# Second attention: value products in runs of eight units, with twelve buffers of exponentials

### What is the reference?

```python
def _L1_xattn_ref(x_1, x_2, Wq, bq, Wk, bk, Wv, bv):
    ...
    q = (x_1 @ Wq.T + bq).reshape(Bt, Tt, N_HEADS, HEAD_DIM).transpose(0, 2, 1, 3)
    k = (x_2 @ Wk.T + bk).reshape(Bt, -1, N_HEADS, HEAD_DIM).transpose(0, 2, 1, 3)
    v = (x_2 @ Wv.T + bv).reshape(Bt, -1, N_HEADS, HEAD_DIM).transpose(0, 2, 1, 3)
    scores = jnp.einsum('bhqd,bhkd->bhqk', q, k) * HEAD_DIM ** (-0.5)
    attn = jax.nn.softmax(scores, axis=-1)
    out = jnp.einsum('bhqk,bhkd->bhqd', attn, v)
    return out.transpose(0, 2, 1, 3).reshape(Bt, Tt, C)
...
x = x + _L1_xattn_ref(_layernorm(x, axis=-1), ctx_1024, ...)
```

### What was edited?

The plan of a chunk goes from seven tiles of three places to four runs. A run of eight units has four places of two score units and then one place of eight value units; a chunk has three such runs and one of four units. The side steps are dealt out anew over the places, in the same order, except that R comes after a place of scores and not after one of values. Four more buffers of exponentials are laid into two tensors that are free by then, so that an exponential waits for the value products of twelve units before and not of eight. The PSUM banks stay as they are: three for scores, two pairs for the side steps. The score units stay four ahead at a run's start.

```diff
         UNITS = CT * H1 // GH
-        SLOTS = 3
+        RUNS = (8, 8, 8, 4)
+        spare1 = (ctxT0[:].rearrange("p i m -> p (i m)"), ctxA[:].rearrange("p g c -> p (g c)"))
+
+        def pslot(g):
+
+            n = g % (PR + PMORE)
+            if n < PR:
+                return p1[:, n, :]
+            return spare1[(n - PR) // 2][:, (n - PR) % 2 * GH * P:((n - PR) % 2 + 1) * GH * P]
+
+        PMORE = 4
...
         PLAN1 = (
-            (("S8",), ("S9",), ("R",)),
-            (("S10",), ("S11",), ("S12",)),
-            (("S13",), ("S14",), ("S15",)),
-            (("S0",), ("S1",), ()),
-            (("M",), ("S2",), ("S3",)),
-            (("S4",), ("S5",), ()),
-            (("S6",), ("S7",), ()))
+            (("S8",), ("S9",), ("R",), ("S10",), ("S11",)),
+            (("S12",), ("S13",), ("S14",), ("S15",), ("S0",)),
+            (("S1",), ("M",), ("S2",), ("S3",), ("S4",)),
+            (("S5",), ("S6",), ("S7",)))
+        PLACES = tuple((r, k) for r in range(len(RUNS)) for k in range(RUNS[r] // 2 + 1))
...
-                                    p1[:, g % PR, i * P:(i + 1) * P],
+                                    pslot(g)[:, i * P:(i + 1) * P],
...
-                for t in range(CT):
-                    for k in range(SLOTS):
-                        if k < 2:
-                            for u in (4 * t + 2 * k + 4, 4 * t + 2 * k + 5):
...
-                        else:
-                            for u in range(4 * t, 4 * t + 4):
-                                values(c, u)
-                        for op in plan1(c, t, k):
-                            side(*op)
+                for r, k in PLACES:
+                    if k < RUNS[r] // 2:
+                        for u in (8 * r + 2 * k + 4, 8 * r + 2 * k + 5):
...
+                    else:
+                        for u in range(8 * r, 8 * r + RUNS[r]):
+                            values(c, u)
+                    for op in plan1(c, r, k):
+                        side(*op)
...
-                if some(g - PR + 1):
-                    act.wait_ge(S("pv1"), g - PR + 1)
-                act.activation(p1[:, g % PR, :], bank[ST1[g % 3]][:], ACT.Exp).then_inc(S("exp1"), 1)
+                if some(g - PR - PMORE + 1):
+                    act.wait_ge(S("pv1"), g - PR - PMORE + 1)
+                act.activation(pslot(g), bank[ST1[g % 3]][:], ACT.Exp).then_inc(S("exp1"), 1)
```

More of the change, by code:

```diff
@@ L1643, in build @@
         PRO1 = tuple(("S", 0, h) for h in range(H1)) + (("S", 1, 0), ("M", 0, 0)) + tuple(("S", 1, h) for h in range(1, SPLIT))
-        SMSEQ = PRO1 + tuple(op for c in range(NCH) for t in range(CT) for k in range(SLOTS) for op in plan1(c, t, k)) + (("R", NCH - 1, 0),)
+        SMSEQ = PRO1 + tuple(op for c in range(NCH) for t, k in PLACES for op in plan1(c, t, k)) + (("R", NCH - 1, 0),)
         SMPOS = {op: i for i, op in enumerate(SMSEQ)}
@@ L1891, in second_tensor @@
             for c in range(NCH):
-                for t in range(CT):
-                    for k in range(SLOTS):
-                        if k < 2:
-                            for u in (4 * t + 2 * k + 4, 4 * t + 2 * k + 5):
[L1896 to L1899, removed]
-                        else:
-                            for u in range(4 * t, 4 * t + 4):
-                                values(c, u)
-                        for op in plan1(c, t, k):
-                            side(*op)
+                for r, k in PLACES:
+                    if k < RUNS[r] // 2:
+                        for u in (8 * r + 2 * k + 4, 8 * r + 2 * k + 5):
+                            if u < UNITS:
+                                scores(c, u)
+                            elif c + 1 < NCH:
+                                scores(c + 1, u - UNITS)
+                    else:
[3 more added lines that the diff above has]
+                        side(*op)
             turn(NCH - 1)
@@ L2015, in second_scalar @@
             for c in range(NCH):
[L2016 to L2026, removed]
+                for r, k in PLACES:
+                    if k < RUNS[r] // 2:
+                        for u in (8 * r + 2 * k + 4, 8 * r + 2 * k + 5):
+                            if u < UNITS:
+                                softmax(c, u)
+                            elif c + 1 < NCH:
+                                softmax(c + 1, u - UNITS)
+                    for kind, d, h in plan1(c, r, k):
+                        if kind == "M":
+                            rows_of_maximum(d)
         moe0[0].close()
```

### Where does the old version spend its time?

The page is one execution under the profiler, slowest core; times in us unless marked ns, Lnnn a source line. Parts: engine busy times, 40 slices in busy tenths (PEclk is TensorE's granted clock), DMA queues, the critical chain, the costliest instruction groups (busy, mean ns, idle before and its releaser), DMA issues. The chain is left out here.

```text
span 1015.5 us, 22296 instructions
## 1 busy us (share of the span) xinstructions
PE 966.8 (95%) x8648; PEld 609.8 (60%) x8648; DVE 494.1 (49%) x1002; ACT 540.1 (53%) x1253; POOL 304.6 (30%) x435
## 2 busy tenths in 40 slices
PE   8999999999999999999998998899999999999987
PEld 5444544544554454555577995666666666666675
DVE  3223223232232332423255453578787887887526
ACT  2544545554454454545557632346666666666753
POOL 5443344353444344444503712711000000010000
PEclk9999999999999999999999999999999999999999
DMA  8456546626537544453210005967566777666200
GB/s 159 149 166 190 174 152 180 190 102 135 147 123 212 128 158 95 129 150 110 74 77 1 2 1 139 228 188 201 151 161 174 178 185 180 176 159 152 86 3 6
DMA packets 103656, 136.36 MB, mean 134 GB/s; under 512 B 64152, under 2 KB 85424, under 8 KB 100880
## 3 DMA queue, kind: packets, MB, share of 16 engines
q1 hardware_dynamic: 99856, 134.22, 48.3%
q10 hardware_dynamic: 3712, 0.92, 0.5%
HBM read 81.48 MB, written 53.07 MB: 132 GB/s over the span
## 5 line engine op out<-in xcount | busy, mean ns | idle before, releaser
L1926 DVE TENSOR_REDUCE mx<-bank 128x1 f32<-128x896 f32 x224 | 234.0, 1086 | 61.2 <-PE bank L1777 58.0
L1987 ACT ACTIVATE p<-bank 128x512 f32<-128x512 f32 x392 | 204.3, 601 | 101.4 <-PE bank L1820 101.2
L556 PE MATMUL bank<-Wv,ctxT 128*128 128x512 f32 (+1 forms) x336 | 151.4, 586 | 0.0
L1820 PE MATMUL bank<-qrows,krows 99*128 99x128 bf16 x1568 | 124.6, 220 | 9.3 <-ACT p L1987 4.6
L625 DVE CUSTOM_DVE_ANT_0 sc<-bank,pen 128x448 f32<-128x448 f32 x112 | 65.7, 620 | 129.4 <-issue 129.4
L1820 PEld LDWEIGHTS bank<-qrows,krows 99*128 99x128 bf16 x1568 | 99.2, 97 | 46.4 <-issue 13.1
L1777 PE MATMUL bank<-krows,qrows 96*128 96x512 bf16 x448 | 123.6, 357 | 3.4 <-DMA krows<-kscr 2.0
L438 POOL CAST kt<-kf 128x512 bf16<-128x512 f32 (+1 forms) x56 | 31.2, 558 | 266.9 <-ACT kf L718 266.9
L1833 PE MATMUL bank<-p,v 128*32 128x128 f32 x3136 | 107.1, 276 | 3.7 <-issue 3.0
L1833 PEld LDWEIGHTS bank<-p,v 128*32 128x32 f32 x3136 | 80.1, 109 | 36.7 <-ACT p L1987 30.4
L556 PEld LDWEIGHTS bank<-Wv,ctxT 128*128 128x128 f32 x336 | 60.0, 190 | 59.1 <-issue 54.5
(11 more groups left out here) (319 smaller groups left out, 1307.7 us busy)
## 6 DMA issues: line engine op xcount, KB each, us to landing
krows<-kscr SPq DMA_DIRECT2D x14, 1536.0 KB, 9.9
krows<-kscr SPq DMA_DIRECT2D x14, 1152.0 KB, 14.4
v<-vscr SPq DMA_DIRECT2D x14, 1004.5 KB, 12.5
vscr<-vpair SPq DMA_DIRECT2D x12, 1004.5 KB, 3.9
kscr<-kt SPq DMA_DIRECT2D x14, 768.0 KB, 3.6
kscr<-kt SPq DMA_DIRECT2D x14, 576.0 KB, 3.0
kscr<-kt SPq DMA_DIRECT2D x14, 512.0 KB, 4.5
ctxB<-ctx SPq DMA_DIRECT2D x56, 112.0 KB, 3.5
```

The costliest lines, as they stand in the source:

```text
L556: ins = pe.matmul(bank[kv_bank(op, s)][:, 0:w * D], turned_context(c)[:, i, k * P:(k + 1) * P], Wv01[:, i, 0:w].rearrange("p w o -> p (w o)"),
L1820: ins = pe.matmul(bank[ST1[g % 3]][:, i * P:(i + 1) * P], krows[half][:, c % R1, krow(h), cols], qrows[:, c % 2, h, :], start=True, stop=True)
L1926: dve.tensor_reduce(mx1[:, c % 2, h:h + 1], psum[:, b:b + 2, :].rearrange("p b n -> p (b n)")[:, 0:CH], AX.X, ALU.max).then_inc(S("smread1 ...
L1987: act.activation(p1[:, g % PR, :], bank[ST1[g % 3]][:], ACT.Exp).then_inc(S("exp1"), 1)
```

### What were the times without the change?

| | before |
|---|---|
| time, median of three runs | 1015.68 us |
| time of the profiled execution | 1017.3 us |
| its span | 1015.5 us |
| TensorE busy with products | 966.8 us (95%) |
| VectorE busy | 494.1 us (49%) |
| ScalarE busy | 540.1 us (53%) |
| value products, L1833 | 107.1 us |
| score products, L1820 | 124.6 us |
| products for the maximum, L1777 | 123.6 us |
| exponentials, L1987, 392 of them | 204.3 us |
| reductions for the maximum, L1926, 224 of them | 234.0 us |
| TensorE's granted clock, share of full speed, 700 to 900 us | 1.00 |

### What did the forecast say?

TensorE was taken to set the pace: 12 us gained at borders against 20 to 24 us lost waiting at full banks gave some 9 us slower, 1025 us, between 1009 and 1037.

### Did it help?

Run time went up by 0.82%.

| | before | after |
|---|---|---|
| time, median | 1015.68 us (5 runs, 1015.0 to 1019.44) | 1024.92 us (5 runs, 1023.89 to 1025.82) |
| ratio after / before | | 1.0082, 95% interval 1.0062 to 1.0101 |
| time of the profiled execution, its span | 1017.3, 1015.5 us | 1025.82, 1024.1 us |
| TensorE's mean granted clock, share of full speed | 0.994 | 0.993 |

What follows compares the result with a forecast made beforehand.

Steps and rivals of the forecast that it cites:

- TensorE sets the pace and its products stay the same: Where the change acts, VectorE and ScalarE wait for TensorE; the change removes none of its products, only borders of value runs.
- 42 borders fewer at 0.29 us give back 12 us: Value runs on TensorE fall from 98 to 56; each border pair saved is worth about 0.29 us, 12 us in all.
- Waits at full banks of about 2.3 us a chunk: Bursts of eight score units make TensorE meet a full PSUM bank at three or four places, costing about 2.3 us a chunk.
- The walk: Hand estimate of TensorE's waits per run of eight: 0.5 us plain, 0.8 with the maximum's rows copied, 1.0 with R.
- Less 0.6 us a chunk that the order of fours has now: Waits the evener order before the change already has, some 0.6 us a chunk, taken off the new waits.
- the 20 to 24 of the forecast: Net loss claimed from TensorE's waits at full PSUM banks over 14 chunks: 20 to 24 us.
- The sum: Whole kernel: 20 to 24 us lost at full banks against 12 gained at borders, so slower by some 9 us.
- the main term: The loss from TensorE's waits at full PSUM banks in score bursts, 20 to 24 us over 14 chunks.
- During the values the other two run dry and can't make up for it: In the eight values of 1.6 us, ScalarE and VectorE run out of work and can't recover the waits.

### Why was the prediction right, and which terms were mis-sized?

The forecast was 1025 us, slower by some 9 us; the kernel took 1024.92 us against 1015.68 (ratio 1.0082, 1.0062 to 1.0101). The main cause: with eight score units in a burst, TensorE fills its three PSUM banks for scores and two bank pairs for side steps faster than ScalarE and VectorE empty them, and stands. Of these side steps S makes the products for the maximum, M turns the maximum's rows and R turns a chunk's sums. From the first score product to the last R, TensorE's standing at full banks rose from 12.1 to 34.9 us, while the borders of the value runs gave back only 9.9. What shows the cause is a pair of kernels in which each reduction and each exponential did half of its columns: in runs of eight that took 20.1 us off (1024.92 to 1004.78 us), in runs of four 6.8 us (1016.05 to 1009.23), and the eights were then the faster ones by 4.5 us.

Point by point:

- *TensorE sets the pace and its products stay the same.* So it was: equal counts, a granted clock of 0.994 and 0.993, and the loss lies in the distances between its steps.
- *42 borders fewer at 0.29 us give back 12 us.* The mechanism was right, the size too large. Four units of values take 1.02 us to the next product and eight 1.89 us, so that a border is worth 0.15 us behind the values and 0.09 ahead, together 0.24 us, or 10 us in all. The step that failed is this size: the 0.20 us between the last weight load of the values and the next load was counted as border, and a unit of values as a quarter of the loads' 0.81 us, 0.20 us; from start to start a unit takes 0.218 us, so that of those 0.20 us only 0.15 are border. The Trainium skill, "TensorEngine Tiling (Array Packing)", section Key Properties, says that a change of tiling mode drains TensorE. The values use 32 columns of weights for each head and the scores 128, and the trace agrees in so far as a border costs 0.24 us; how much of that is the change of mode, and how much the change from bf16 to float32, no run here separates.
- *Waits at full banks of about 2.3 us a chunk.* Measured are 34.9 us over 14 chunks, 2.5 each, and in the second to the ninth chunk 2.27 or 2.28 us each. The walk put 1.0 us into the run of eight with R, 0.5 into a plain one and 0.8 into the one with M; they stood 0.92, 0.39 and 0.89 us, and the run of four 0.07. Ahead of R, TensorE stood 9.1 us more than its shortest distance in 13 chunks, behind VectorE's read-out and a reduction, as forecast. This was not R's doing: with R moved behind the values the side step that then came third stood there instead (1025.51 us), and with that place left empty the waits went to the score units, behind ScalarE, and to the first S of the next run (1024.92 us).
- *Less 0.6 us a chunk that the order of fours has now.* In the five evenest chunks of the kernel before it was 0.63 to 0.70 us, over all 14 chunks 12.1 us, 0.86 each. So full banks cost 22.8 us more, inside the 20 to 24 of the forecast.
- *The sum.* The borders gave 9.9 us and not 12, and the full banks took 22.8. The forecast put nothing for standstills at banks that were not full; these came to some 3 us less, and the stretch began 1.1 us earlier. The last two were not foreseen and made up for the smaller gain at the borders. So the main term was right in mechanism and size, and that the sum meets the measured time to a tenth is partly luck.
- *During the values the other two run dry and can't make up for it.* The trace shows it: ScalarE stood 2.12 us and VectorE 1.28 us ahead of a plain run, and then both ran through it without a pause. The Trainium skill, "TensorEngine Tiling (Array Packing)", section PSUM Bottleneck, says that tiling speeds TensorE's products but not the emptying of PSUM, which may become the bottleneck. Here the trace shows emptying as the slower side for the scores, which are not tiled: a place of scores and an S step take TensorE 0.83 us, ScalarE 1.01 us (a quarter of 4.03) and VectorE 1.02 us (a fifth of 5.08).

### What carries over to other kernels?

Grouping like work saves borders, but a group longer than the buffers between the engines turns an even flow into bursts: compare, for one burst, what each engine needs to fill and to empty a bank, and what the other engines do meanwhile. Here the buffers of exponentials grew from eight to twelve, while the three score banks and the two bank pairs, which were what ran full, stayed as they were. And before moving the one step that stands waiting, ask what its wait hides: when two engines both lag, the wait goes to the next step.

### What was not expected?

- The two engines' delays hide each other. Halving the reductions alone took 5.1 us off, halving the exponentials alone 9.8, both together 20.1: the 5.2 us beyond the sum come back only when neither holds the burst. The profiles show the same: at full banks TensorE stood some 10, 9 and 31 us less.
- TensorE stands still now and then, often in or just behind a run of values, for up to 1.39 us in the rows shown, with nothing in the profile that releases it. Together with those between score units or ahead of a side step whose bank was not full, such standing comes to some 15 and 14 us in the two profiles with runs of four and to between 8 and 18 us in the six with eights, so it does not grow with the runs by themselves. A DMA queue of the page gives a hint:

```profile
q8 instruction: 61, 1.00, 0.4%
```

By name and size these are 61 packets of instructions, of 16 KB each, in the kernel after. The eight profiles have 88 standstills of 0.25 us or more with no bank to wait for, and 78 of them end between 1.1 and 1.9 us after such a packet has ended, although these spans cover only a tenth of the time. So most of them look like waits for instructions; as no run changed this, the cause is not shown.
